# Layer normalisations moved to GpSimd, small products moved to the score banks, the input turned at the end of a band

## The edit

The two layer normalisations (two halves each) move from VectorE to GpSimd, each right behind the power that gives its scale; the first one from k = 4 to k = 3. The ranks and the gate logits get places of their own in the unused ends of the two banks of scores, in place of ps_vy, with the waits that this needs. The ranks are made in k = 2 in place of k = 1, the logits in k = 5 in place of k = 4, and the steps of the gate on VectorE shift accordingly. TensorE turns the input of band j+3 at the end of k = 5 in place of that of band j+2 at the start of k = 0.

```diff
@@ -214,8 +214,11 @@
         ps_qk = psum("ps_qk", [P, G, BT])
         ps_tr = ps_qk[:].rearrange("p g (h t) -> p g h t", h=2)
         ps_vy = psum("ps_vy", [P, 2, C])
-        ps_rk = ps_vy[:, 0, 0:3 * E]
-        ps_s = [psum(f"ps_s{i}", [P, UNITS[0], KS, UW]) for i in range(2)]
+        NSC = UNITS[0] * KS * UW
+        ps_sc = [psum(f"ps_s{i}", [P, 512]) for i in range(2)]
+        ps_s = [t[:, 0:NSC].rearrange("p (u r c) -> p u r c", u=UNITS[0], r=KS) for t in ps_sc]
+        ps_rk = ps_sc[0][:, NSC:NSC + 3 * E]
+        ps_lg = ps_sc[1][:, NSC:NSC + 2 * E].rearrange("p (h e) -> p h e", h=2)
         ps_t = [psum(f"ps_t{i}", [P, UNITS[0], P]) for i in range(2)]
         ps_o = [psum(f"ps_o{i}", [P, HG, QS, UNITS[0] * 2 * QS]) for i in range(2)]
 
@@ -570,15 +573,6 @@
             def body(j):
                 for k in range(BATS):
                     n, o, g3 = j.at(2), j.at(-2), j.at(-3)
-                    if k == 0 and n.inside:
-                        for count in due(ln1_done, n.lin(2, 2)):
-                            pe.wait_ge(ln1_done, count)
-                        for count in due(ln2_turned_kept, j.lin(1, -2)):
-                            pe.wait_ge(ln2_turned_kept, count)
-                        for count in due(k_kept, n.lin(1)):
-                            pe.wait_ge(k_kept, count)
-                        turn(xn, ps_tr).then_inc(ln1_turned, 1)
-
                     if j.inside:
                         if k == 0:
                             for count in due(q_spread, j.lin(G, G)):
@@ -587,6 +581,12 @@
                                 pe.wait_ge(k_kept, count)
                         for count in due(scores_masked, j.lin(BATS, k - 1)):
                             pe.wait_ge(scores_masked, count)
+                        if k == 4 and g3.inside:
+                            for count in due(gate_steps, g3.lin(GATE, 16)):
+                                pe.wait_ge(gate_steps, count)
+                        if k == 1 and g3.inside:
+                            for count in due(logits_kept, g3.lin(1, 1)):
+                                pe.wait_ge(logits_kept, count)
                         row = j.key_row(NB) * PW
                         g = k % G
                         for u in range(UNITS[k // G]):
@@ -595,6 +595,24 @@
                             qs = q_bd[:, j.parity, g, 2 * pair:2 * pair + 2].rearrange("p t h q -> p (t h q)")
                             mm = pe.matmul(ps_s[k % 2][:, u], qs, keys, start=True, stop=True)
                         mm.then_inc(scores_made, 1)
+                    if k == 2 and g3.inside:
+                        for count in due(gate_steps, g3.lin(GATE, 8)):
+                            pe.wait_ge(gate_steps, count)
+
+                        for n_, (who, at) in enumerate(((low_sb, 2), (ones_sb, 1), (ones_sb, 0))):
+                            mm = pe.matmul(ps_rk[0:HT, :], who[0:HT, 0:HT], ohz[0:HT, at:at + 3, :].rearrange("p a e -> p (a e)"),
+                                           start=(n_ == 0), stop=(n_ == 2))
+                        mm.then_inc(ranks_made, 1)
+                    if k == 5 and o.inside:
+                        for count in due(ln2_turned_kept, o.lin(1, 1)):
+                            pe.wait_ge(ln2_turned_kept, count)
+                        for count in due(logits_kept, o.lin(1)):
+                            pe.wait_ge(logits_kept, count)
+                        for h in range(2):
+                            for c in range(G):
+                                mm = pe.matmul(ps_lg[0:HT, h], xn2T[:, c, HT * h:HT * h + HT], gw_sb[:, c, :],
+                                               start=(c == 0), stop=(c == G - 1))
+                        mm.then_inc(logits_made, 1)
 
                     b, kb = lag(j, k, 3)
                     if b.inside:
@@ -636,21 +654,9 @@
 
                             mm = project(ps_qk[:, g, :].rearrange("p (t r c) -> p r t c", t=NT, r=QS), wq, x_hl, g)
                         mm.then_inc(q_made, 1)
-                    if k == 1 and g3.inside:
-                        for count in due(gate_steps, g3.lin(GATE, 8)):
-                            pe.wait_ge(gate_steps, count)
-                        for count in due(x1_made, j.lin(1, -1)):
-                            pe.wait_ge(x1_made, count)
-
-                        for n_, (who, at) in enumerate(((low_sb, 2), (ones_sb, 1), (ones_sb, 0))):
-                            mm = pe.matmul(ps_rk[0:HT, :], who[0:HT, 0:HT], ohz[0:HT, at:at + 3, :].rearrange("p a e -> p (a e)"),
-                                           start=(n_ == 0), stop=(n_ == 2))
-                        mm.then_inc(ranks_made, 1)
                     if k == 2 and n.inside:
                         for count in due(x1_made, j.lin(1, -1)):
                             pe.wait_ge(x1_made, count)
-                        for count in due(gate_steps, g3.lin(GATE, 16)):
-                            pe.wait_ge(gate_steps, count)
                         for h in range(2):
                             parts = [(x_, w, c) for c in range(G) for x_, w in ((0, 0), (0, 1), (1, 0))]
                             for at, (x_, w, c) in enumerate(parts):
@@ -671,24 +677,12 @@
                         for g in range(G):
                             mm = project(ps_qk[:, g, :], wk_, x_hl, g)
                         mm.then_inc(k_made, 1)
-                    if k == 4 and o.inside:
-                        for count in due(ln2_turned_kept, o.lin(1, 1)):
-                            pe.wait_ge(ln2_turned_kept, count)
-                        for count in due(v_kept, j.lin(1, 3)):
-                            pe.wait_ge(v_kept, count)
-                        for h in range(2):
-                            for c in range(G):
-                                mm = pe.matmul(ps_vy[0:HT, h, 0:E], xn2T[:, c, HT * h:HT * h + HT], gw_sb[:, c, :],
-                                               start=(c == 0), stop=(c == G - 1))
-                        mm.then_inc(logits_made, 1)
                     b = j.at(-1)
                     if k == 5 and b.inside:
                         for count in due(heads_high, j.lin(1)):
                             pe.wait_ge(heads_high, count)
                         for count in due(heads_low, j.lin(1)):
                             pe.wait_ge(heads_low, count)
-                        for count in due(logits_kept, j.lin(1, -1)):
-                            pe.wait_ge(logits_kept, count)
                         for count in due(v_kept, j.lin(1, 3)):
                             pe.wait_ge(v_kept, count)
                         for h in range(2):
@@ -699,6 +693,15 @@
                                 mm = pe.matmul(ps_vy[0:HT, h, :], heads, wo[w][:, g, :],
                                                start=(at == 0), stop=(at == len(parts) - 1))
                         mm.then_inc(attention_projected, 1)
+                    n3 = j.at(3)
+                    if k == 5 and n3.inside:
+                        for count in due(ln1_done, n3.lin(2, 2)):
+                            pe.wait_ge(ln1_done, count)
+                        for count in due(ln2_turned_kept, j.lin(1, -1)):
+                            pe.wait_ge(ln2_turned_kept, count)
+                        for count in due(k_kept, n3.lin(1)):
+                            pe.wait_ge(k_kept, count)
+                        turn(xn, ps_tr).then_inc(ln1_turned, 1)
 
             run(pe, body)
             pe.wait_ge(table_steps, TAB_STEPS)
@@ -816,9 +819,6 @@
                     dve.wait_ge(made, count)
                 dve.tensor_scalar(var[0:HT, :], mv[0:HT, :, 1], eps, None, ALU.add).then_inc(done, 1)
 
-            def normalise(dst, src, mv, rsd, h, done):
-                dve.tensor_scalar(dst, src, mv[0:HT, h, 0:1], rsd[0:HT, h:h + 1], ALU.subtract, ALU.mult).then_inc(done, 1)
-
             def norms(j, at):
 
 
@@ -855,13 +855,6 @@
                         dve.wait_ge(v_stored[n2.parity], count)
                     dve.tensor_tensor(v_sb[0:HT, n2.parity], ps_vy[0:HT],
                                       bv_sb[0:HT].broadcast_to([HT, 2, C]), ALU.add).then_inc(v_kept, 1)
-                if at in (9, 10) and o.inside:
-                    h = at - 9
-                    for count in due(ln2_scale, o.lin(1, 1)):
-                        dve.wait_ge(ln2_scale, count)
-                    for count in due(tokens_dispatched[o.parity], o.turn(64)):
-                        dve.wait_ge(tokens_dispatched[o.parity], count)
-                    normalise(xn2[0:HT, o.parity, h, 0:C], x1_sb[0:HT, o.parity, h, :], mv2, rs2, h, ln2_done)
                 if at == 13 and n3.inside:
                     for count in due(x_loaded[n3.parity], n3.turn(16, 16)):
                         dve.wait_ge(x_loaded[n3.parity], count)
@@ -877,29 +870,22 @@
                     for count in due(attention_projected, b.lin(1)):
                         dve.wait_ge(attention_projected, count)
```

(44 more changed lines are left out.)

## What the kernel has to compute

```python
# x: (4, 56, 56, 256) fp32
x = x + attention(ln(x, 1e-6))     # 8 heads of 32, window of 7 x 7 neighbours, projections q, k, v, o
t = x.reshape(4, 3136, 256)
n = ln(t, 1e-5)
probs = softmax(n @ gate_w + gate_b)               # 8 experts
vals, idx = top_k(probs, 2)
t = t + sum_over_top2(vals * (gelu(n @ W1[e] + b1[e]) @ W2[e] + b2[e]))   # 256 -> 512 -> 256
```

## The kernel as it stood

| | |
|---|---|
| Median of 3 runs | 2091.5 us |
| The profiled execution's own time | 2077.06 us |
| Its span | 2075.2 us |
| Mean granted TensorE clock | 0.954 |
| Busy: TensorE, VectorE, ScalarE, GpSimd | 89%, 70%, 54%, 54% |
| Between 400 and 600 us: TensorE, VectorE, ScalarE, GpSimd | 182.31, 179.65, 128.16, 121.65 us of 200 |
| The input is turned (TensorE, start) | 664.08, 685.69 us |
| GpSimd, power of the variance, line 1233 and 1256 | 719 ns, 728 ns mean |
| GpSimd, biasing of the residual, 112x512, line 1238 | 1279 ns mean |
| GpSimd, product of probabilities, line 1224 | 0.69 us (128x300), 0.52 us (128x200) |
| GpSimd, one issue of the dispatch, line 1263 | 988 ns mean, and about 0.3 us between two |
| VectorE, second normalisation and first, 112x256, line 820 | 835 ns and 430 ns mean (600 to 831 us) |

### Profiler output for the unedited kernel

How to read it: one execution, slowest core, us unless ns; L and a number is a source line. 1 busy time by engine, 2 the same in 40 slices (tenths; PEclk the granted TensorE clock), 3 DMA queues, 4 the chain that set the end, 5 groups by cost and what they waited for, 6 DMA issues and landing times. The chain is left out here.

```text
span 2075.2 us, 58206 instructions
## 1 busy us (share of the span) xinstructions
PE 1853.1 (89%) x13904; PEld 1757.8 (85%) x13905; DVE 1453.6 (70%) x5091; ACT 1128.9 (54%) x3781; POOL 1130.4 (54%) x1166
## 2 busy tenths in 40 slices
PE   2789899989898999999989999399999999999996
PEld 2688888888888888888988888389999999999996
DVE  2578889999987889889899997544444444444553
ACT  1456666666665656656666665244444444444443
POOL 0345665666655656656666665535555555555554
PEclk8789999999998999999999997599999999999998
DMA  2686766666666666666666665467777777877784
GB/s 86 115 137 130 136 129 133 130 134 132 129 123 119 127 129 138 122 121 140 118 135 131 129 129 112 130 164 161 163 157 158 162 162 162 160 159 163 160 163 79
DMA packets 247853, 283.65 MB, mean 137 GB/s; under 512 B 23961, under 2 KB 212697, under 8 KB 247536
## 3 DMA queue, kind: packets, MB, share of 16 engines
q1 hardware_dynamic: 206528, 228.02, 49.8%
q0 software_dynamic: 41280, 55.11, 17.7%
HBM read 200.36 MB, written 85.19 MB: 138 GB/s over the span
## 5 line engine op out<-in xcount | busy, mean ns | idle before, releaser
L1296 POOL DMA_INDIRECT out<-f_y,f_id x212 | 342.1, 1614 | 347.3 <-DMA out<-f_y,f_id 267.5
L1224 POOL TENSOR_TENSOR s_sb<-s_sb,rs 128x300 f32<-128x300 f32 x336 | 195.8, 583 | 458.2 <-DVE rs L992 455.9
L624 PE MATMUL ps_o<-pT,v_win 100*128 100x64 f32 x3136 | 417.0, 281 | 23.9 <-DMA v_win<-v_pad 20.7
L624 PEld LDWEIGHTS ps_o<-pT,v_win 100*128 100x128 f32 x3136 | 396.9, 200 | 44.2 <-issue 26.0
L726 PE MATMUL pf_h<-f_xT,f_w 128*128 128x256 f32 x1696 | 385.6, 380 | 3.4 <-DMA f_w<-in_W 2.0
L1144 ACT ACTIVATE s_sb<-s_sb,mx 128x100 f32<-128x100 f32 x784 | 289.2, 370 | 118.3 <-DVE mx L982 113.9
L726 PEld LDWEIGHTS pf_h<-f_xT,f_w 128*128 128x128 f32 x1696 | 315.2, 191 | 43.3 <-DMA f_w<-in_W 2.4
L1057 DVE CAST f_hh<-f_h 128x512 fp32r<-128x512 f32 x212 | 100.9, 476 | 310.8 <-ACT f_h L1186 270.6
L972 DVE SCALAR_TENSOR_TENSOR s_sb<-ps_s,mask_sb 64x200 f32<-64x200 f32 (+1 forms) x672 | 267.7, 398 | 60.5 <-PE ps_s L596 45.2
L1186 ACT ACTIVATE f_h<-pf_h,b_sb 128x256 f32<-128x256 f32 x424 | 177.7, 470 | 184.1 <-PE pf_h L726 103.5
L596 PE MATMUL ps_s<-k_pad,q_bd 128*128 (+1 forms) x1568 | 275.8, 304 | 0.6 <-DVE s_sb L972 0.6
(11 more groups left out here) (132 smaller groups left out, 3839.7 us busy)
## 6 DMA issues: line engine op xcount, KB each, us to landing
v_win<-v_pad SPq DMA_DIRECT2D x560, 140.0 KB
f_w<-in_W SPq DMA_DIRECT2D x106, 512.0 KB
f_x<-slots SPq DMA_DIRECT2D x106, 272.0 KB
x_in<-in_x SPq DMA_DIRECT2D x56, 224.0 KB, 11.6
v_pad<-v_sb SPq DMA_DIRECT2D x224, 56.0 KB
x_res<-in_x SPq DMA_DIRECT2D x56, 224.0 KB, 10.2
out<-x_sb SPq DMA_DIRECT2D x56, 224.0 KB
slots<-xn,pos POOLq DMA_INDIRECT x224
```

The costliest lines, as they stand in the source:

```text
L624: mm = pe.matmul(dst, v_win[0:KK, b.parity, 2 * (U0[kb // G] + u) + t, P * g:P * g + P], pT[0:KK, kb % 2, u, HG * QQ * t:HG * QQ * (t + 1) ...
L1224: pool.tensor_tensor(s_sb[:, kb, 0:n, :], s_sb[:, kb, 0:n, :], rs[:, kb, 0:n].unsqueeze(2).broadcast_to([P, n, KK]), ALU.mult).then_inc(pr ...
L1296: pool.indirect_dma_start(out, bass.IndirectOffsetOnAxis(ap=f_id[:, i.slot(4), h, :], axis=0), f_y[:, i.parity, h, :], None, compute_op=AL ...
```

## Forecast, written ahead of the run

TensorE, busy about 181 of every 200 us, would lose two waits (1.85 us a band), but GpSimd's ring of about 21.7 us, against 21.5 now, would replace them: 2088 us, within 2010 to 2145.

## On the chip

Run time went up by 8.1%.

The changed kernel takes 2258.33 us (median of 10 runs, 2249.68 to 2262.3) against 2087.17 us before (10 runs): a ratio of 1.0811, 95% interval 1.0787 to 1.0835, so it is 171 us slower. The whole loss lies in the attention stage: TensorE begins the experts' first products at 1528.9 us in place of 1352.4, and from the first to the last of them it takes about 700 us in both kernels.

The account below looks back on a forecast made before the run.

Parts of the forecast that it names:

- Two waits of TensorE vanish: Attention stage, TensorE: waits for rank chain and input turning go, 1.85 us a band, at most about 100 us.
- GpSimd gets a ring through the landing: GpSimd's order: second normalisation waits for the previous band's dispatch to land, ahead of query spread and second batch's probabilities.
- The ring's size: GpSimd, per band: 12.7 us of back-to-back work plus about 9 us of landing, about 21.7 us against 21.5 now.
- strongest way to slower: GpSimd's ring: landing 10 us, normalisations 0.65 us each, ring 23.1 us, time about 2180 us; slower overall had chance 0.38.
- TensorE's waits only change place, and the time stays: TensorE, attention stage: waits move to the turning of the probabilities; time stays, 2088 us predicted.
- Ranks and logits in the score banks: TensorE: of this move, the value projection's wait for the rank chain was counted, 36.2 us in 1000 us.

Follow-up runs that it names:

- the new order: The changed kernel's places of ranks, logits, gate steps and turning; with both normalisations back on VectorE, 2175.1 us, ratio 1.0399 to the kernel before.

## Review

### Why the prediction was wrong

The forecast was no change, 2088 us within 2010 to 2145; measured were 2258 us, 8.1% more. The main cause is a ring through GpSimd, longer than forecast. The second normalisation stands there behind a wait for the landing of the last dispatch and ahead of the query spreads, the products of the probabilities, the other normalisation and the next dispatch. With the landing wait alone taken away (the normalised tokens in a tile of their own; their payload in the dispatch left out), the kernel took 2137 us: 121 of the 171 us.

- **Two waits of TensorE vanish.** The prediction saw TensorE wait for the ranks of the tokens and for the turning of the input, 1.85 us a band together. Right: the wait for the rank chain (36.2 us in 1000) and that for the turning of the input in the changed kernel are gone. That this gives up to 100 us was only a bound, and none of it came: with the late turning alone the kernel took 2101 us, 0.6% slower than before, and the waits stood elsewhere.
- **GpSimd gets a ring through the landing.** Right in kind: in the changed kernel GpSimd waited for the landing in 22 of some 40 bands, and between two such waits in a row one landing followed the other after 24.50 us.
- **The ring's size: 12.7 us of work and 9 us of landing, 21.7 us.** This step failed. In the band of 24.50 us the landing took 8.84 us and the work 15.66 us. The 9 us came out partly by luck: before the change, where VectorE waited for it, the landing took 9.5 to 11.6 us (median 10.0), in the changed kernel 7.6 to 10.8 us (median 8.9). The mis-sized term is the normalisation on GpSimd, put at 0.55 us a half from an addition twice as wide, and measured at 1.21 us; four of them make 2.7 of the 3 us. The addition was the wrong row to scale from: it adds two tensors and took 1.28 us for 512 elements a row, 2.5 ns each; subtracting and scaling by two per-partition numbers took 4.7 ns an element. The prediction's strongest way to slower named this ring at 23.1 us and 2180 us, still too small. The mean band was 25.4 us (22.0 before), 0.9 us more than this ring; what fills the rest in the bands without a long landing wait isn't shown.
- **TensorE's waits only change place, and the time stays.** The place was right: TensorE waited 49.8 us for GpSimd's products, 48 times. That the time stays failed, by the ring and by an omission: the sum had no term for the clock. In the changed kernel the granted clock from 200 to 1200 us is 0.83, before 0.98. With 14 idle multiplications a band put into TensorE's waits the clock was back at 0.98 between 400 and 800 us and the kernel took 2206 us, 53 us less with more work. The ring then nearly sets the pace: GpSimd waited for the landing in 34 bands, one ring took 24.12 us and the mean band was 24.3 us.
- **Ranks and logits in the score banks.** The third miss: the prediction counted only the wait that they remove and gave their new places no price. With both normalisations back on VectorE the kernel still took 2175 us, 85 us more than before, and with these small products alone moved it took 2175 us too. Their gate steps on VectorE had shifted by two or three places, and the last one, a conversion of 112x4 positions, fell into GpSimd's spreading of the queries: 1.44 us in place of 0.16, ahead of the fourth batch's mask. The mask came late, three waits of TensorE of 0.4 to 0.6 us stood within 4 us, and in the band looked at the clock ran at 1.2 GHz for about six microseconds (0.86 from 200 to 1200 us). With 13 idle multiplications a band in these waits the clock was 1.00 and the kernel took 2128 us, 47 us less, with the conversion still at 1.44 us: so much at least is the clock's. With the conversion moved behind the fourth batch's maximum instead, it took 0.15 us and the kernel 2112 us.

The parts don't add up to 171 us (121 for the landing wait, 53 for the multiplications in the changed kernel, 83 for the two normalisations, 85 for the new order): each is what one edit gave back with the others in place. The normalisations on GpSimd cost 83 us on top of the new order (2175 to 2258), and the first one alone put back on VectorE (2184 us) gives most of that back: the ring, shortened to about 22 us, is below the band of 23.9 us, and GpSimd waited for the landing only twice in 1000 us. The normalisations on GpSimd with the old order were not tried, nor the later conversion in the changed kernel, where it took 1.08 us on average. The second one alone put back gave 2441 us, with VectorE waiting up to 4.8 us for the late landing ahead of the values; why TensorE then waits up to 9.2 us was read from the trace and not tested. What the last 25 us of the new order are (2112 against 2087) stays open; the trace of that kernel, with both normalisations on VectorE and the conversion moved, shows a wait of 1.00 us before the output projection, with no named cause, 0.49 us behind another, and a low clock after them.

The Trainium skill (GPSIMD Engine Reference, Performance versus the Vector engine) puts elementwise work on GpSimd at roughly half VectorE's speed, for an addition of two tensors. This trace has 1.21 against 0.40 us, a factor of three, for the subtraction and scaling by per-partition numbers; for this operation the measured factor decides.

The Trainium skill (SBUF — State Buffer, Who interferes with whom) says that copies, casts and operations with a scalar can take a pair of ports that VectorE shares with GpSimd, and that whoever comes second waits for the whole instruction. The traces agree: with the small products moved, the conversion ended within 0.02 us of the spread of the queries, and in the kernel before a half of the second normalisation took 1.67 us beside a spread and 0.40 us alone:

```profile
652.59 1.67 DVE L820 TENSOR_SCALAR xn<-x_sb,mv,rs 112x256 f32<-112x256 f32 x1
```

### What to carry to other kernels

When work moves to an engine with an in-order queue, write down every wait that comes with it and everything behind it in that queue, and close the loop: if the wait is for something that this queue issues later, work plus latency is a floor for the period, and each term of it needs a price for that very operation on that engine. A wait removed from TensorE is a gain only if the other engines can follow; short waits that come close together can cost more through the clock than through their length (here 1.6 us of waits a band, and six microseconds at half the clock behind them), so compare instructions per microsecond and granted clock, not busy share. Small VectorE steps belong where GpSimd is not in the middle of a long instruction.

### What the runs showed of the hardware

- A half of a layer normalisation (112x256 fp32, subtract and multiply by per-partition numbers) takes 1.21 us on GpSimd and, alone, 0.40 us on VectorE.
- A VectorE conversion of 112x4 elements took 1.44 us beside a GpSimd product of 128x896, and a variance step of 112x2 2.62 us beside back-to-back GpSimd work (0.17 us alone); the 64x200 masks beside the same spread kept their 0.74 us for two.
- Waits of 0.63, 0.37 and 0.64 us within 4 us were followed by six microseconds at 1.2 GHz, though TensorE had no wait in them; in the kernel before, waits of 1.1 and 0.7 us about 8 us apart were not. With 13 extra multiplications a band in the three waits, the clock was 1.00 and the kernel 47 us faster.
- The four indirect stores of 112 rows each landed 9.5 to 11.6 us after the last issue ended in the kernel before (median 10.0), 7.6 to 10.8 us in the changed one (median 8.9), in the 22 bands of each, from 200 to 1200 us, where an engine waited for them.
